# Second-attention scores of eight heads in four row tiles and four banks every second step, in a decoder layer on eight cores

## The chip, the cores and the metric

The kernel runs as one program on the 8 cores of one Trainium2 chip, each with its share of the batch. The time is that of one execution in device microseconds, of the slowest core; no core talks to another.

## What is computed

One decoder layer with the norms behind the sums, on x of 64 x 128 x 256 (batch, tokens, width) in float32. Cut to what matters:

```python
# first attention: 16 heads of 64; softmax over the query axis (axis=2)
q, k, v = (einsum('bsd,hpd->bhsp', x, w) + bias for w, bias in ...)
attn = softmax(einsum('bhqp,bhkp->bhqk', q, k) / 8, axis=2)
x1 = layernorm(x + concat(attn @ v) @ l_w.T + l_b)
# second attention: 16 query heads of 16, 4 key/value heads, over a context
q = (x1 @ Wq).reshape(B, S, 16, 16)
k, v = ((ctx @ W).reshape(B, S, 4, 16) for W in (Wk, Wv))   # each used by 4 heads
scores = q @ k.T * 0.25 + w_t * log1p(abs(ct_i - ct_j)) + (1 - mask) * -1e9   # ct = cumsum(deltas)
x2 = layernorm(x1 + concat(softmax(scores) @ v) @ Wo)
# feed-forward, then five steps of a spiking neuron
y = square(relu(x2 @ W_fc.T)) @ W_proj.T
out = layernorm(x2 + spikes(y) / 5)
```

## The kernel before

**Tiling.** A core has 8 of the 64 sequences, in 4 groups of two (256 tokens, `T`). Each group goes through 8 steps (`STEPS`): in a step of the first attention two of the 16 heads are projected and attended, in a step of the second attention four heads (one of 8 units of the group: 2 sequences, 4 units each), in a step of the feed-forward 128 of the 1,024 hidden columns. Most products are made in three terms of float32r (low x high, high x low, high x high), which `product3` (L351) and `add_product3` (L356) issue; a few are plain float32, which is two records a matmul in the trace.

**Order.** Every engine has an order of its own, written by hand: a loop over 62 steps, and in it a list of `turn(task, n, lag, every)`, which calls the task in step n if its own number, n minus its lag, is due. The groups overlap: while group g+1 is in the first attention (lags 0 to 9), group g is in the second (lags 10 to 20) and group g-1 in the feed-forward (lags 21 to 36). A step opens on TensorE with `scores_self`. Steps 0 to 31 have query/key projections (`qk_proj`), every even one a value projection (`v_proj`); from step 34 nothing of the first attention is left. An engine takes its tasks strictly in the order of its list.

**Banks.** PSUM's eight banks are given out by name, and `use_bank(name, semaphore, count)` makes TensorE wait until the last user of a bank has been read. SS is two banks: columns 0 to 255 for the first attention's scores, 256 to 511 for the second's. HC has the feed-forward's hidden columns in its first half and the first attention's context in the other. PT takes the transposed weights of the second attention, and in steps 1, 3, 5, 7 a projection. QK takes projections, keys and queries of the second attention; Y1 the first attention's output and the transposes of x1; PV the value product, the output product and the transposes of x2; Y2 the feed-forward's output.

**The second attention,** by lag: `x1_transposed` (9, TensorE), `x1_copy` (10, ScalarE), `queries` (10, L485, TensorE), `queries_copy` and `queries_rest` (their high and low parts, ScalarE and VectorE), `keys` (9, L465; the 4 key heads, each 4 times side by side), `keys_copy` and `keys_rest`. `scores_x` (10) makes one unit in each step: two key heads with two query heads each, so two row tiles of 32 rows, each into its own bank of SS. `maxima_x` (L879, VectorE) adds the time bias, writes the scores to p_sb, reduces them to a maximum per row (four instructions a unit) and raises `s2_read`. `exponentials_x` (11, L681, ScalarE), `sums_x` (11, VectorE), `weights_normed` (11, GpSimd, L1003), `weights_T` (12, L509, four transposes into PT), `weights_copy` (12, L688, PT to pT), `weighted_values` (13, every second step, L526, four column tiles), `output_copy`, `heads_out` (17 and 20, L535), `residual_x` and `norm_x`, `x2_transposed` (21). p_sb has two buffers.

**What runs beside it** and is named in the prediction: `maxima_self` and `exponentials_self` (L814, L631; the self scores of a step), `qk_copy` (L620, L622), `context_self` (L425), `attn_out` (L356), `ffn_up` (L351 into HC), `relu` and `hidden_part` (L706, L711), `square`, `h_rest`, `ffn_down`. The waits of the two tasks in question:

```python
use_bank("SS", s2_read, j + 1)                                      # scores_x
use_bank("HC" if h_bank(k) is HC else "QK", h_relu, k + 1)          # ffn_up
```

## Time and profile before

| what | us |
|---|---|
| median of 3 runs (lowest, highest) | 312.97 (311.62, 312.98) |
| the profiled execution | 314.08 |
| its span on the slowest core (core 5) | 311.5 |
| spans of the eight cores | 304.8 to 311.5 |
| busy TensorE, weight loads | 282.6 (91%), 243.5 (78%) |
| busy ScalarE, VectorE, GpSimd | 215.6 (69%), 171.5 (55%), 93.6 (30%) |

The span is from the first to the last instruction of the core; the rest of the execution's own time lies around it. Matmuls are pipelined: one starts some 0.12 us behind another but is shown for about 0.28, so the distance from start to start says what it costs, and a busy TensorE is not one at its peak. The names q_sb, k_sb, bank_y and the like leave out buffer numbers, so q_lo in a row is the low part of the second attention's queries.

### The profile page before, as it was taken

What the parts mean: (1) busy time and instruction counts of PE and PEld (TensorE: products, weight loads), DVE (VectorE), ACT (ScalarE), POOL (GpSimd) and SP (SyncE); (2) the same over time, 40 slices, a digit from 0 to 9 for tenths busy, and PEclk for the clock granted to TensorE, in tenths of its full rate; (3) what the DMA queues carried; (4) which work ended last, traced back from release to release, by engine and by line L of the source; (5) the groups of instructions that cost most, each with busy time, mean ns of one, the idle gap of its engine ahead of it and who ended that gap; (6) DMA issues with size and microseconds to landing.
All of it is one profiled execution on the core that took longest, in us unless ns stands there. A gap on an engine that the chain in (4) does not pass through costs nothing.

```text
span 311.5 us, 6915 instructions; the slowest of 8 cores (304.8 to 311.5 us)
## 1 busy us (share of the span) xinstructions
PE 282.6 (91%) x2360; PEld 243.5 (78%) x2360; DVE 171.5 (55%) x625; ACT 215.6 (69%) x817; POOL 93.6 (30%) x113
## 2 busy tenths in 40 slices
PE   8699999788999999999999999999988988996960
PEld 8698888577887977797888798989866776795950
DVE  2346566764344574463455744734466883765665
ACT  4568787486779866876977777669857758853640
POOL 1023152013225222222553033334340534651430
PEclk9899999997999999999999999999999998998895
DMA  6989621300000020000000100000000000000000
GB/s 114 241 177 335 209 72 49 93 11 2 0 2 1 20 75 29 1 2 0 2 18 3 67 2 2 1 3 0 2 1 2 0 35 2 1 2 34 3 34 34
DMA packets 8962, 13.10 MB, mean 42 GB/s; under 512 B 1888, under 2 KB 3424, under 8 KB 8928
## 3 DMA queue, kind: packets, MB, share of 16 engines
q1 hardware_dynamic: 8928, 12.67, 14.4%
q8 instruction: 19, 0.31, 0.4%
q14 instruction: 15, 0.12, 0.1%
HBM read 11.61 MB, written 1.05 MB: 41 GB/s over the span
## 4 chain that ended last, share of the span: by engine, by line
PE 73%; DVE 12%; ACT 7%; issue 3%; DMA 2%; POOL 1%; SPq 1%; DVEq 0%; ACTq 0%
PE bank_qk L351 18%; PE bank_y L356 13%; PE bank_hc L351 6%; PE bank_scores L415 6%; PE bank_hc L425 5%; PE bank_scores L356 5%; PE bank_pt L509 4%; PE bank_y L351 3%; PE bank_qk L485 3%; DMA pT<-in_weights 2%; ACT p_sb L681 2%; PE bank_pv L526 2%; DVE bn L776 2%; PE bank_pv L535 2%; DVE p_sb L879 2%
## 5 line engine op out<-in xcount | busy, mean ns | idle before, releaser
L979 POOL TENSOR_TENSOR vn<-v_sb,rsum 128x256 f32<-128x256 f32 x32 | 22.7, 710 | 133.9 <-DVE rsum L820 133.9
L681 ACT ACTIVATE p_sb<-p_sb,negmax 128x128 f32<-128x128 f32 x128 | 49.5, 389 | 7.0 <-DVE negmax L879 7.0
L631 ACT ACTIVATE e_sb<-bank_scores,negmax 128x128 f32<-128x128 f32 x128 | 45.4, 372 | 0.7 <-DVE negmax L814 0.5
L879 DVE CUSTOM_DVE_ANT_0 p_sb<-bank_scores,tbias 128x128 f32<-128x128 f32 x128 | 29.5, 287 | 26.5 <-PE bank_scores L356 22.5
L1011 POOL TENSOR_TENSOR h_lo<-h_sb,h_hi 128x256 fp32r<-128x256 f32 x32 | 26.3, 823 | 57.2 <-ACT h_hi L711 21.4
L1003 POOL TENSOR_TENSOR p_sb<-p_sb,rsum 128x512 f32<-128x512 f32 x32 | 33.3, 1039 | 13.8 <-DVE rsum L887 13.8
L814 DVE TENSOR_REDUCE negmax<-bank_scores 128x4 f32<-128x512 f32 x32 | 22.0, 689 | 12.4 <-PE bank_scores L415 12.1
L415 PE MATMUL bank_scores<-q_sb,k_sb 64*128 64x128 f32 x256 | 22.9, 297 | 5.1 <-ACT k_sb L622 3.3
L351 PE MATMUL bank_qk<-x_hi,wqk_lo 128*128 128x256 f32 x112 | 25.5, 309 | 1.6 <-DVE q_lo L869 1.0
L631 ACT ACTIVATION_READ_ACCUMULATOR e_sb<-bank_scores,negmax 128x1 f32 x128 | 26.9, 210 | 0.0
L415 PEld LDWEIGHTS bank_scores<-q_sb,k_sb 64*128 64x128 f32 x256 | 16.9, 186 | 12.0 <-issue 5.9
L706 ACT ACTIVATE relu_sb<-bank_hc 128x256 f32<-128x256 f32 x28 | 10.8, 384 | 19.4 <-PE bank_hc L351 19.1
L681 ACT ACTIVATION_READ_ACCUMULATOR p_sb<-p_sb,negmax 128x1 f32 x128 | 24.1, 188 | 0.0
L351 PE MATMUL bank_qk<-x_hi,wqk_hi 128*128 128x256 f32 x112 | 22.8, 285 | 0.0
L351 PE MATMUL bank_qk<-x_lo,wqk_hi 128*128 128x256 f32 x112 | 22.7, 285 | 0.0
L425 PE MATMUL bank_hc<-e_sb,vn 128*64 128x128 f32 x256 | 21.0, 285 | 0.6 <-ACT relu_sb L706 0.6
L356 PE MATMUL bank_y<-wpj_hi,h_lo 128*128 128x256 f32 x64 | 20.9, 326 | 0.6 <-POOL h_lo L1011 0.5
L834 DVE TENSOR_TENSOR ctx_lo<-bank_hc,ctx_hi 128x256 fp32r<-128x256 f32 x32 | 13.5, 423 | 14.1 <-ACT ctx_hi L638 13.9
L620 ACT ACTIVATE q_sb<-bank_qk,qb_scaled 128x256 f32<-128x256 f32 x28 | 13.5, 482 | 9.8 <-PE bank_qk L351 9.7
L351 PEld LDWEIGHTS bank_qk<-x_hi,wqk_lo 128*128 128x128 f32 x112 | 17.7, 196 | 3.2 <-DVE q_lo L869 1.5
L509 PE MATMUL bank_pt<-ident_sb,p_sb 128*128 128x128 f32 x128 | 20.1, 280 | 0.0
L688 ACT COPY pT<-bank_pt 128x512 f32<-128x512 f32 x32 | 18.8, 589 | 1.7 <-PE bank_pt L509 1.7
(174 smaller groups left out, 775.1 us busy)
## 6 DMA issues: line engine op xcount, KB each, us to landing
pT<-in_weights SPq DMA_DIRECT2D x5, 256.0 KB, 5.4
x_raw<-in_xT SPq DMA_DIRECT2D x4, 256.0 KB, 3.7
c_raw<-in_cT SPq DMA_DIRECT2D x4, 256.0 KB, 2.9
x<-in_weights SPq DMA_DIRECT2D x4, 256.0 KB, 4.6
x_res<-in_x SPq DMA_DIRECT2D x4, 256.0 KB, 2.7
out<-result SPq DMA_DIRECT2D x4, 256.0 KB, 2.0
y_sb<-in_weights SPq DMA_DIRECT2D x3, 256.0 KB, 5.7
vb_sb<-in_v_b SPq DMA_DIRECT2D x4, 128.0 KB, 7.8
```

The costliest lines, as they stand in the source:

```text
L351: last = pe.matmul(dst, w[wp](c), m[mp](c), start=(t == 0), stop=(t == len(terms) - 1))
L356: mm = pe.matmul(dst, w[wp], m[mp], start=first and t == 0, stop=last and t == 2, skip_group_check=True, **tile)
L415: last = pe.matmul(SS[:, hh, tok], k_sb[rows, i % 2, tok], q_sb[rows, i % 2, tok], start=True, stop=True)
L425: last = pe.matmul(HC[rows, T + b * P:T + (b + 1) * P], vn[:, i % 2, b, rows], e_sb[:, i % 2, hh, b, :], start=True, stop=True)
L509: last = pe.transpose(PT[:, h * P:(h + 1) * P], p_sb[:, j % 2, h, :], ident_sb[:, :])
L631: last = act.activation(e_sb[:, i % 2, hh, b, :], SS[:, hh, b * P:(b + 1) * P], ACT.Exp, bias=negmax1[:, i % 2, n:n + 1], accum_out=sums1[ ...
L681: last = act.activation(p_sb[:, j % 2, h, :], p_sb[:, j % 2, h, :], ACT.Exp, scale=-1.0, bias=negmax2[:, j % 2, h:h + 1], accum_out=sums2[ ...
L814: dve.tensor_reduce(negmax1[:, i % 2, :].rearrange("p (h b) -> p h b", h=2), SS[:, :, S1_COLS].rearrange("p h (b q) -> p h b q", b=G), AX. ...
L879: last = dve.tensor_tensor_reduce(p_sb[:, j % 2, h, :], SS[:, h // 2, T + h % 2 * P:T + (h % 2 + 1) * P], tbias[:, g % 2, b, :], -1.0, LAR ...
L979: pool.tensor_tensor(vn[:, i % 2, :, :].rearrange("p b (h d) -> p b h d", h=2), v_sb[:, i // 2 % 2, :, i % 2 * P:(i % 2 + 1) * P].rearrang ...
L1003: pool.tensor_tensor(p_sb[:, j % 2, :, :], p_sb[:, j % 2, :, :], rsum2[:, j % 2, :].unsqueeze(2).to_broadcast([P, REP, P]), ALU.mult)\
L1011: pool.tensor_tensor(h_lo[:, k % H_BUFS, :], h_sb[:, k % H_BUFS, :], h_hi[:, k % H_BUFS, :].bitcast(F32), ALU.subtract).then_inc(h_ready, 1)
```

## The change

The query columns of Wq are put in another order, and each key head is stored twice instead of four times, so that the keys are one product of 128 columns instead of two (`keys`, and half the elements in `keys_copy` and `keys_rest`). `scores_x` makes two units at once, in every second step: four key heads in four row tiles of 32 rows, term by term, into four banks, of which two are HC and PT; it waits for the readers of all three names, and the next users of these banks wait for `s2_read`. The first such block of a group stands behind `v_proj`, the others at the old place. `maxima_quad` reads two units one after the other, and p_sb has four buffers. The queries go through bank SS and stand behind `qk_proj`, the transposes of x1 one step later, `v_proj` ahead of `ffn_up`, and on ScalarE `weights_copy` ahead of `qk_copy`. The exponentials still come one unit a step, unit 2d in the step behind the block and unit 2d+1 in the one behind that.

```diff
+QUADS = UNITS // 2
+P_BUFS = 4
...
-        wq2_sb, wk2_sb = sb("wq2_sb", [DC, D]), sb("wk2_sb", [DC, D])
+        wq2_sb, wk2_sb = sb("wq2_sb", [DC, D]), sb("wk2_sb", [DC, P])
...
-        kz_hi, kz_lo = sb("kz_hi", [2, DC, T], F32R), sb("kz_lo", [2, DC, T], F32R)
+        kz_hi, kz_lo = sb("kz_hi", [2, T], F32R), sb("kz_lo", [2, T], F32R)
...
-        p_sb = sb("p_sb", [2, REP, P])
+        p_sb = sb("p_sb", [P_BUFS, REP, P])
...
+        def s2_out(kv):
+
+            return (HC[:, 0:T], PT[:, 0:T], SS[:, 0, S2_COLS], SS[:, 1, S2_COLS])[kv]
...
-                for t in range(DC):
-                    for c in range(DC):
-                        last = pe.matmul(QK[:, t * T:(t + 1) * T], wk2_sb[:, c, t * P:(t + 1) * P], c_raw[:, c, :],
-                                         start=(c == 0), stop=(c == DC - 1))
+                for c in range(DC):
+                    last = pe.matmul(QK[:, 0:T], wk2_sb[:, c, :], c_raw[:, c, :], start=(c == 0), stop=(c == DC - 1))
...
-                use_bank("QK", q2_evac, g + 1)
+                use_bank("SS", q2_evac, g + 1)
...
-            def scores_x(j):
-
-                g, s = divmod(j, UNITS)
-                b, jp, t = s // KV, s % KV // 2, s % 2
+            def scores_x(d):
+
+                g, s = divmod(d, QUADS)
+                b, t = divmod(s, DC)
...
-                use_bank("SS", s2_read, j + 1)
-                for kvl in range(2):
-                    rows = slice(kvl * HD + jp * 2 * XD, kvl * HD + (jp + 1) * 2 * XD)
-                    tok = slice(b * P, (b + 1) * P)
-                    last = add_product3(SS[:, kvl, S2_COLS], [q[rows, t, tok] for q in (q2_hi, q2_lo)],
-                                        [k[rows, :, t, tok] for k in (kz_hi, kz_lo)], True, True,
-                                        tile_position=(rows.start, 0))
+                use_bank("HC", s2_read, 2 * d + 1)
+                use_bank("PT", s2_read, 2 * d + 1)
+                use_bank("SS", s2_read, 2 * d + 2)
+                tok = slice(b * P, (b + 1) * P)
+                for term, (qp, kp) in enumerate(((q2_lo, kz_hi), (q2_hi, kz_lo), (q2_hi, kz_hi))):
+                    for kv in range(KV):
+                        rows = slice(2 * XD * kv, 2 * XD * (kv + 1))
+                        last = pe.matmul(s2_out(kv), qp[rows, t, tok], kp[rows, :, tok], start=(term == 0),
+                                         stop=(term == 2), skip_group_check=True, tile_position=(rows.start, 0))
                 last.then_inc(s2_mm, 1)
+
+            def scores_x_first(d):
+                if d % QUADS == 0:
+                    scores_x(d)
+
+            def scores_x_more(d):
+                if d % QUADS:
+                    scores_x(d)
...
                 turn(scores_self, n, 1)
-                turn(queries, n, 10, STEPS)
                 turn(context_self, n, 2)
+                turn(x1_transposed, n, 10, STEPS)
                 turn(ffn_down, n, 24)
                 turn(x2_transposed, n, 21, STEPS)
                 turn(heads_out, n, 20, STEPS, 1)
                 turn(weights_T, n, 12)
                 turn(qk_proj, n, 0)
+                turn(queries, n, 10, STEPS)
                 turn(attn_out, n, 2)
-                turn(scores_x, n, 10)
+                turn(scores_x_more, n, 10, 2)
                 turn(keys, n, 9, STEPS)
                 turn(values_and_times, n, 5, STEPS)
+                turn(v_proj, n, 0, 2)
+                turn(scores_x_first, n, 10, 2)
                 turn(ffn_up, n, 21)
                 turn(heads_out, n, 17, STEPS, 0)
                 turn(weighted_values, n, 13, 2)
-                turn(x1_transposed, n, 9, STEPS)
-                turn(v_proj, n, 0, 2)
...
                 turn(values_copy, n, 6, STEPS)
-                turn(x1_copy, n, 10, STEPS)
                 turn(output_copy, n, 20, STEPS, 1)
                 turn(distances, n, 6, STEPS)
                 turn(exponentials_x, n, 11)
-                turn(queries_copy, n, 10, STEPS)
                 turn(time_log, n, 7, STEPS)
                 pieces_turn(weight_hi, n, 1, 1)
                 turn(context_part, n, 2)
+                turn(x1_copy, n, 10, STEPS)
                 turn(x2_part, n, 21, STEPS)
                 turn(exponentials_self, n, 1)
+                turn(weights_copy, n, 12)
                 turn(y_copy, n, 31, STEPS)
                 turn(qk_copy, n, 0)
+                turn(queries_copy, n, 10, STEPS)
                 turn(output_copy, n, 17, STEPS, 0)
                 turn(rsqrt_guess, n, 20, STEPS, 1)
-                turn(weights_copy, n, 12)
...
+            def maxima_quad(d):
+                maxima_x(2 * d)
+                maxima_x(2 * d + 1)
...
-                turn(queries_rest, n, 10, STEPS)
...
-                turn(maxima_x, n, 10)
+                turn(queries_rest, n, 10, STEPS)
+                turn(maxima_quad, n, 10, 2)
...
-    wk = np.broadcast_to(np.asarray(L0_xattn_Wk).reshape(D, KV, 1, XD), (D, KV, REP, XD)).reshape(D, D)
+    wk = np.broadcast_to(np.asarray(L0_xattn_Wk).reshape(D, KV, 1, XD), (D, KV, 2, XD)).reshape(D, P)
+    wq = np.asarray(L0_xattn_Wq).reshape(D, KV, 2, 2, XD).transpose(0, 2, 1, 3, 4).reshape(D, D)
```

**TensorE, step 10,** where the first group's second-attention scores begin (wv: value projection; wait names in brackets are semaphores). Before, from the last matmul of the first attention's output on:

```order
L356 MATMUL bank_y1<-lw_lo,ctx_hi 128x256
L356 MATMUL bank_y1<-lw_hi,ctx_hi 128x256
L356 MATMUL bank_scores<-kz_hi,q2_lo 128x256 [waits exp1,kz_evac,q2_evac]
L356 MATMUL bank_scores<-kz_lo,q2_hi 128x256
L356 MATMUL bank_scores<-kz_hi,q2_hi 128x256
L356 MATMUL bank_scores<-kz_hi,q2_lo 128x256
L356 MATMUL bank_scores<-kz_lo,q2_hi 128x256
L356 MATMUL bank_scores<-kz_hi,q2_hi 128x256
L351 MATMUL bank_y2<-wv_hi,x_lo 128x256 [waits v_evac]
```

And now, from the end of the value projection on:

```order
L357 MATMUL bank_y2<-wv_hi,x_hi 128x256 x2
L507 MATMUL bank_hc<-kz_hi,q2_lo 128x256 [waits qk_evac,cx_evac,q2_evac,kz_evac]
L507 MATMUL bank_pt<-kz_hi,q2_lo 128x256
L507 MATMUL bank_scores<-kz_hi,q2_lo 128x256 x2
L507 MATMUL bank_hc<-kz_lo,q2_hi 128x256
L507 MATMUL bank_pt<-kz_lo,q2_hi 128x256
L507 MATMUL bank_scores<-kz_lo,q2_hi 128x256 x2
L507 MATMUL bank_hc<-kz_hi,q2_hi 128x256
L507 MATMUL bank_pt<-kz_hi,q2_hi 128x256
L507 MATMUL bank_scores<-kz_hi,q2_hi 128x256 x2
L421 MATMUL bank_scores<-q_sb,k_sb 128x128 [waits s2_read,qk_evac]
```

Scores of twelve matmuls instead of six stand between the value projection and the next self scores, which wait for `s2_read` as they did, now with nothing between.

**TensorE, step 38,** in the last group (fc: feed-forward up, pj: feed-forward down, ident: transposes of the weights). Before:

```order
L509 MATMUL bank_pt<-ident_sb,p_sb 128x128 [waits pt_evac,pn_ready]
L509 MATMUL bank_pt<-ident_sb,p_sb 128x128 x3
L356 MATMUL bank_scores<-kz_hi,q2_lo 128x256 [waits s2_read]
L356 MATMUL bank_scores<-kz_lo,q2_hi 128x256
L356 MATMUL bank_scores<-kz_hi,q2_hi 128x256
L356 MATMUL bank_scores<-kz_hi,q2_lo 128x256
L356 MATMUL bank_scores<-kz_lo,q2_hi 128x256
L356 MATMUL bank_scores<-kz_hi,q2_hi 128x256
L351 MATMUL bank_hc<-x2T_hi,wfc_lo 128x256 [waits h_relu]
```

And now:

```order
L523 MATMUL bank_pt<-ident_sb,p_sb 128x128 x3
L507 MATMUL bank_hc<-kz_hi,q2_lo 128x256 [waits s2_read,pt_evac,h_relu]
L507 MATMUL bank_pt<-kz_hi,q2_lo 128x256
L507 MATMUL bank_scores<-kz_hi,q2_lo 128x256 x2
L507 MATMUL bank_hc<-kz_lo,q2_hi 128x256
L507 MATMUL bank_pt<-kz_lo,q2_hi 128x256
L507 MATMUL bank_scores<-kz_lo,q2_hi 128x256 x2
L507 MATMUL bank_hc<-kz_hi,q2_hi 128x256
L507 MATMUL bank_pt<-kz_hi,q2_hi 128x256
L507 MATMUL bank_scores<-kz_hi,q2_hi 128x256 x2
L357 MATMUL bank_hc<-x2T_hi,wfc_lo 128x256 [waits s2_read]
```

The block waits for `pt_evac`, and the feed-forward product behind it, which waited for `h_relu` alone, waits for `s2_read`.

## Rows read from the trace of the kernel before

**Rows 1.** The page: the chain that ended last, shares of the span by engine

```profile
PE 73%; DVE 12%; ACT 7%; issue 3%; DMA 2%; POOL 1%; SPq 1%; DVEq 0%; ACTq 0%
```

**Rows 2.** Windows: us from the start: length, busy us of each engine, PEclk, DMA share, GB/s

```profile
59.30:143.87 84.57, 80.92 (x703) 68.44 (x702) 43.32 (x184) 61.84 (x253) 22.00 (x27) 0.98 0.07 22
143.87:222.64 78.77, 78.48 (x696) 67.81 (x693) 39.54 (x166) 61.46 (x244) 27.80 (x34) 1.00 0.03 10
222.64:283.00 60.36, 54.76 (x430) 44.59 (x426) 39.98 (x173) 41.53 (x157) 23.79 (x25) 0.97 0.02 6
```

**Rows 3.** Timeline of TensorE, step 16: start, us, instruction, count, [idle before]

```profile
103.29 0.28 PE L356 MATMUL bank_y<-lw_hi,ctx_hi 128*128 128x256 f32 x1
103.50 0.39 PE L356 MATMUL bank_scores<-kz_hi,q_lo 32*128 32x256 f32 x2
103.73 0.28 PE L356 MATMUL bank_scores<-kz_lo,q_hi 32*128 32x256 f32 x2
103.84 0.28 PE L356 MATMUL bank_scores<-kz_hi,q_hi 32*128 32x256 f32 x2
104.06 0.50 PE L351 MATMUL bank_qk<-wv_hi,x_lo 128*128 128x256 f32 x2
...
105.69 0.49 PE L415 MATMUL bank_scores<-q_sb,k_sb 64*128 64x128 f32 x4
```

**Rows 4.** Timeline of TensorE, step 17: keys, output product, value product in column tiles

```profile
110.18 1.99 PE L465 MATMUL bank_qk<-c_raw,wk_sb 128*128 128x256 f32 x8
112.01 1.03 PE L535 MATMUL bank_pv<-wo_sb,o2T 128*128 128x256 f32 x4
112.97 0.64 PE L526 MATMUL bank_pv<-pT,vpad 128*32 128x256 f32 x8
```

**Rows 5.** Waits of TensorE: who for whom, us in total, times, longest us

```profile
PE bank_y L472 <- DVE x L797: 1.9, 2, 1.6
PE bank_scores L415 <- DVE negmax L879: 1.8, 3, 1.1
...
PE bank_qk L351 <- DVE q_lo L869: 1.0, 2, 0.8
```

**Rows 6.** Timeline of TensorE, start of the first group (steps 9 to 12)

```profile
58.71 0.66 PE L472 MATMUL bank_y<-ident_sb,x 128*128 128x128 f32 x4 [1.59 <-DVE x L797]
59.30 0.71 PE L415 MATMUL bank_scores<-q_sb,k_sb 64*128 64x128 f32 x8
...
73.32 0.71 PE L415 MATMUL bank_scores<-q_sb,k_sb 64*128 64x128 f32 x8 [1.13 <-DVE negmax L879]
```

**Rows 7.** Timeline of all engines, step 27

```profile
188.49 0.47 ACT L620 ACTIVATE q_sb<-bank_qk,qb_scaled 128x256 f32<-128x256 f32 x1 [0.83 <-PE bank_qk L351]
...
189.65 0.50 PE L351 MATMUL bank_hc<-x2T_hi,wfc_lo 128*128 128x256 f32 x2
189.77 0.29 DVE L879 CUSTOM_DVE_ANT_0 p_sb<-bank_scores,tbias 128x128 f32<-128x128 f32 x1 [1.84 <-PE bank_scores L356]
...
190.41 0.28 DVE L879 CUSTOM_DVE_ANT_0 p_sb<-bank_scores,tbias 128x128 f32<-128x128 f32 x1
...
190.55 0.64 PE L526 MATMUL bank_pv<-pT,vpad 128*32 128x256 f32 x8
...
190.66 0.38 ACT L706 ACTIVATE relu_sb<-bank_hc 128x256 f32<-128x256 f32 x1 [0.85 <-PE bank_hc L351]
```

**Rows 8.** Timeline of ScalarE and TensorE, steps 38 and 39

```profile
259.92 0.59 ACT L688 COPY pT<-bank_pt 128x512 f32<-128x512 f32 x1 [0.43 <-PE bank_pt L509]
...
260.37 0.50 PE L351 MATMUL bank_hc<-x2T_hi,wfc_lo 128*128 128x256 f32 x2
...
261.38 0.39 ACT L706 ACTIVATE relu_sb<-bank_hc 128x256 f32<-128x256 f32 x1 [0.87 <-PE bank_hc L351]
...
264.61 0.38 ACT L706 ACTIVATE relu_sb<-bank_hc 128x256 f32<-128x256 f32 x1
```

**Rows 9.** Windows: steps 27 and 28 (columns as in rows 2)

```profile
184.46:199.67 15.21, 15.21 (x138) 13.24 (x138) 8.84 (x38) 11.41 (x48) 4.69 (x6) 1.00 0.01 2
```

More of the change, by code:

```diff
@@ L161, in decoder_layer @@
         q2_hi, q2_lo = sb("q2_hi", [DC, T], F32R), sb("q2_lo", [DC, T], F32R)
-        p_sb = sb("p_sb", [2, REP, P])
-        negmax2, sums2, rsum2 = (sb(n, [2, REP]) for n in ("negmax2", "sums2", "rsum2"))
+        p_sb = sb("p_sb", [P_BUFS, REP, P])
+        negmax2, sums2, rsum2 = (sb(n, [P_BUFS, REP]) for n in ("negmax2", "sums2", "rsum2"))
         pT = sb("pT", [4, REP * P])
@@ L481, in queries @@
                 pe.wait_ge(x1t_evac, g + 1)
[L482 removed]
+                use_bank("SS", q2_evac, g + 1)
                 for t in range(DC):
                     for c in range(DC):
[L485 removed]
+                        last = pe.matmul(SS[:, t, S2_COLS], wq2_sb[:, c, t * P:(t + 1) * P], x1T[:, c, :],
                                          start=(c == 0), stop=(c == DC - 1))
                 last.then_inc(q2_mm, 1)
[L489 to L492 removed]
+            def scores_x(d):
+                g, s = divmod(d, QUADS)
+                b, t = divmod(s, DC)
                 if s == 0:
@@ L508, in weights_T @@
                 for h in range(REP):
-                    last = pe.transpose(PT[:, h * P:(h + 1) * P], p_sb[:, j % 2, h, :], ident_sb[:, :])
+                    last = pe.transpose(PT[:, h * P:(h + 1) * P], p_sb[:, j % P_BUFS, h, :], ident_sb[:, :])
                 last.then_inc(pt_mm, 1)
@@ L514, in weighted_values @@
                 g, r = divmod(m, UNITS // 2)
-                b, jp = divmod(r, 2)
+                b, t = divmod(r, 2)
                 pe.wait_ge(pt_evac, 2 * m + 2)
@@ L521, in weighted_values @@
                     pe.wait_ge(o2_evac, G * g + 1)
-                for t in range(DC):
+                for pair in range(KV // 2):
                     for kvl in range(2):
-                        kv = 2 * t + kvl
+                        kv = 2 * pair + kvl
                         rows = slice(2 * XD * kv, 2 * XD * (kv + 1))
                         last = pe.matmul(PV[rows, b * T:(b + 1) * T],
-                                         vpad[:, g % 2, b, kv, XD * (1 - jp):XD * (3 - jp)],
-                                         pT[:, (2 * m + t) % 4, kvl * T:(kvl + 1) * T], start=(jp == 0),
-                                         stop=(jp == 1), tile_position=(0, rows.start), skip_group_check=True)
+                                         vpad[:, g % 2, b, kv, XD * (1 - t):XD * (3 - t)],
+                                         pT[:, (2 * m + pair) % 4, kvl * T:(kvl + 1) * T], start=(t == 0),
+                                         stop=(t == 1), tile_position=(0, rows.start), skip_group_check=True)
                 last.then_inc(pv_mm, 1)
@@ L662, in keys_copy @@
                 act.wait_ge(kr_mm, g + 1)
-                act.wait_ge(s2_mm, past(UNITS * g))
+                act.wait_ge(s2_mm, QUADS * g)
                 for jl in range(2):
-                    last = act.mul(kz_hi[:, jl, :, :], QK[:, :].rearrange("p (t k) -> p t k", t=DC),
-                                   kmask_sb[:, jl:jl + 1])
+                    last = act.mul(kz_hi[:, jl, :], QK[:, 0:T], kmask_sb[:, jl:jl + 1])
                 last.then_inc(kz_part, 1)
@@ L674, in queries_copy @@
                 act.wait_ge(q2_mm, g + 1)
-                act.wait_ge(s2_mm, past(UNITS * g))
-                act.copy(q2_hi[:, :, :], QK[:, :].rearrange("p (t q) -> p t q", t=DC)).then_inc(q2_part, 1)
+                act.wait_ge(s2_mm, QUADS * g)
+                act.copy(q2_hi[:, :, :], SS[:, :, S2_COLS]).then_inc(q2_part, 1)
             def exponentials_x(j):
+                u = j % P_BUFS
                 act.wait_ge(s2_read, j + 1)
                 for h in range(REP):
-                    last = act.activation(p_sb[:, j % 2, h, :], p_sb[:, j % 2, h, :], ACT.Exp, scale=-1.0,
-                                          bias=negmax2[:, j % 2, h:h + 1], accum_out=sums2[:, j % 2, h:h + 1])
+                    last = act.activation(p_sb[:, u, h, :], p_sb[:, u, h, :], ACT.Exp, scale=-1.0,
+                                          bias=negmax2[:, u, h:h + 1], accum_out=sums2[:, u, h:h + 1])
                 last.then_inc(exp2, 1)
@@ L1077 @@
         "l_b": np.asarray(L0_attn_l_b).reshape(D),
-        "wq2": tiles(L0_xattn_Wq),
+        "wq2": tiles(wq),
         "wk2": tiles(wk),
```

25 lines of the change are left out of this document (12 added, 13 removed).

## The prediction

> **What bounds the kernel now.** I began with the chain that ended last [rows 1]: TensorE carries 73% of it, VectorE 12%, ScalarE 7%. Then the stretches of the program [rows 2], cut where steps 10, 22 and 32 begin (a step is one turn of the order table; it opens with its self scores). From 59.30 to 222.64 us TensorE has work nearly all of the time (80.92 of 84.57 us, then 78.48 of 78.77), ScalarE 61.84 and 61.46. So up to step 32 a microsecond of TensorE work taken away is a microsecond won, unless a new wait takes its place. From there to 283 us, where nothing is left of the first attention's projections, TensorE is busy for 54.76 of 60.36 us, and the reader must see there who waits for whom: that part is a ring of ScalarE, TensorE and VectorE. All sums are made against the profiled execution, 314.08 us (span 311.5); the median of the three runs is 312.97, 1.1 lower, and the forecast is given on that median. About 0.5% (1.6 us) is what a measurement of this kernel can tell from no change.
>
> **The scores.** One step's block before is six matmuls [rows 3]: two at 103.50, two at 103.73, two at 103.84, and the next instruction at 104.06. The two row tiles already run side by side, so the block costs 0.56 us, not six times 0.12. Going into it costs 0.09 more: the matmul ahead starts at 103.29, and 0.21 passes instead of the 0.12 between its like. Per step 0.65 us. After the change the four tiles of two steps stand in one block. No row shows four row tiles. Bounds: nothing more than two further starts (rows of a pair have one printed start), 0.65 us in all; or the tiles pair by pair, three more spacings of 0.11, 0.98 us. I take the first, with 0.01 for the extra starts, since its nearest row, four column tiles of the value product [rows 4], puts eight matmuls of 256 columns into 0.64 us, which in a row at 0.12 would need 0.96. So every second step sheds 0.64 us. Steps 11, 13, ... 31, 11 of them, lie where TensorE is the bound: **-7.0 us**. The other side of the bound would leave -3.4.
> On this the Trainium skill, page TensorE: Matmul & The Clock Gate, Part 3, gives four row tiles a speedup of 3.07, not 4. By that, an estimate, each of the three terms would take a third longer, some 0.1 us a block and 1.1 us over these 11; no row here shows it.
>
> **The keys.** Eight records take 1.83 us [rows 4], 110.18 to 112.01; four are left, about 0.91, so -0.92. At steps 17 and 25 this is on the path: **-1.8 us**. At 9 and 33 the next thing waits for the norm of x1 on VectorE anyway: nothing. The shorter copies (ScalarE, VectorE) are off the path: nothing; without the norm's cover they would be worth half a microsecond each.
>
> **Waits that go.** Self scores wait for the four reductions that read the same banks, 1.8 us in three places [rows 5], all at the end of odd steps, which now have no second-attention scores. Of the longest (1.13, step 11, [rows 6]) about 0.5 comes back: the ring self scores, maximum, four exponentials, query/key copy then sets the step. **-1.3**. At the start of a group [rows 6] the transposes of x1 wait 1.59 for x1; now self scores (0.71) and the context product of much the same length go first, 1.4 in that wait. The query/key product waits 0.8 for the rest of the queries in the same bank [rows 5], with 0.1 of entry; now it stands ahead. First group: -1.4 and -0.9. Second group, where what is left of the two sums in rows 5 (0.3 and 0.2) lies, with their entries: -0.8. Third: nothing. Together **-3.1**.
>
> **Waits that come, up to step 31.** Reductions begin 0.12 us after TensorE may go on (189.65 to 189.77), follow each other by 0.21, and the last of four ends at 190.69 [rows 7]. So the first four, which free banks HC and PT, are over 1.1 us after the block with the signal, all eight after 1.95. What covers that? In ordinary even steps the value projection, 1.63 us [rows 3]: 104.06 to 105.69, then feed-forward up, 0.90 [rows 7], 189.65 to 190.55. Steps 22, 24, 28, 30: covered. Steps 12, 14, 16, 20 have no feed-forward: 0.32 each, 1.3. The first block of a group comes behind the value projection: at steps 10 and 18 nothing covers, 1.95 each, 3.9; at step 26 feed-forward up waits 1.1 for bank HC. Sum **+6.3**. The value projection waits for nothing new; VectorE's copy of its result stands behind the eight reductions, but is wanted over 3 us later. The copy of the transposed weights on ScalarE now stands ahead of the query/key copy; in full steps it falls into an idle stretch there (0.83 us before q_sb, [rows 7]), else it fills the ring to 4.5 us, about what TensorE has to do.
> Up to step 31: -7.0 - 1.8 - 1.3 - 3.1 + 6.3 = **-6.9 us**.
>
> **From step 32.** No value projection is left to cover anything. Queued behind the wait is feed-forward up, and behind that ReLU and square on ScalarE, and behind those the next exponentials (ScalarE takes them in that order). Take step 38 [rows 8]: copy of weights from 259.92 to 260.51, ReLU at 261.38, so 0.87 idle after the copy and 0.43 before it. After the change the score block waits for that copy (it needs bank PT), then: signal 0.06 (an estimate, half of what lies between 189.65 and 189.77), block 0.56, start of the reductions 0.12, four of them 0.93, signal 0.08, feed-forward up until ReLU can start 1.01 (260.37 is the place of that product, ReLU 261.38; the like with 189.65 and 190.66 in [rows 7] is 1.01). That is 2.76 us idle after the copy, against 1.30 in both places: +1.46. The odd step in between is full on ScalarE and gives nothing back (ReLU follows the copy directly at 264.61). Steps 32, 34, 38 and 40 pay this; at step 36 the chain of the second norm is longer, where the four further reductions ahead of it cost what its own wait absorbs: nothing. 4 x 1.46 = **+5.8 us**. Bounds: 0.3 a step if copies turn out to come earlier (+1.2), or 2.4 where the eight reductions also hold the norm at step 36 (+8.5).
>
> **Sum.** -6.9 + 5.8 = -1.1; with the small gains on ScalarE and VectorE in the key copies (0.5 at most over the last group, where ScalarE is in the ring) -1.6: 312.5 for the profiled execution, **311.4 us** on the median. The terms' bounds give 308 to 315 for this case.
>
> **Rivals.**
> A, the late waits are covered and most of the gain stays. TensorE would reach the block before ScalarE's exponentials are through, and what is waited for falls under them. For it: 0.43 us of idle before the copy [rows 8] show that TensorE is late there, not ScalarE. Against: the block now waits for the copy itself. With +1.2 in place of +5.8: 306.8 us.
> B, the other side: ScalarE becomes the bound in the full steps 22 to 31. Its busy time in two such steps is 11.41 of 15.21 us [rows 9]. ReLU is issued behind the value projection there, so ScalarE stands idle for about 2.5 us ahead of it (the projection's 1.63 and the 0.85 of [rows 7]); with 0.8 to 1.1 elsewhere that is 14.7 to 15.0, against TensorE's new 14.57. It decides where the idle time before ReLU passes 3 us. Then two steps take 15.7 instead of 14.57: 5 x 1.13 = +5.7, **317.1 us**. The Trainium skill, page TensorEngine Tiling (Array Packing), Performance Considerations, says that after a fourfold speedup on TensorE the copy out of PSUM may become the bottleneck, and the reads of PSUM are what this rival and my own late waits turn on.
> C, the change doesn't do what it says: four tiles run as two pairs. 0.33 more for 11 blocks up to step 31 and 4 later: +5.0, 316.4 us. The four column tiles of [rows 4] speak against it.
>
> **Chances.** My case 0.50 (308 to 315: of it 0.23 faster by over 0.5%, 0.22 within, 0.05 slower), A 0.22 (faster), B 0.20 (0.16 slower, 0.04 within, as half of it would leave 314), C 0.08 (0.05 slower, 0.03 within). Faster 0.45, within 0.5% 0.29, slower 0.26. The range reaches from A's value less its spread, 306, to B's, 317.
>
> **What would show it.** Right: score blocks of 12 matmuls with starts in three bunches of four, 16 of them at about 0.57 us; self scores waiting some 1.9 us behind two of them; feed-forward up waiting for negmax at steps 26, 32, 34, 38, 40, about 1 us each; step 22 reached some 3 to 5 us sooner after step 10's start, step 32 about 7 us sooner than 222.64 and most of that gone by step 42. Wrong: starts in pairs (C); a busy ScalarE with TensorE idle between 144 and 216 us (B); no idle ScalarE beyond 1.5 us before ReLU after 216 us (A). The forecast is wrong above all if the late waits have another size than 1.46.

## The result, and the profile after

| | median us (lowest to highest) | executions |
|---|---|---|
| before | 312.73 (311.62 to 312.98) | 4 |
| after the change | 326.22 (325.77 to 327.05) | 4 |
| ratio | 1.044, 95% interval 1.041 to 1.047 | |

The change made the kernel 4.4% slower; the forecast was 311.4 us, its range 306 to 317. Ratios, here and below, are of the means of fast executions; the medians of e3, e6, e10 and e11 also hold one slow execution each. The chain that ended last, on the page after (answers to [rows 1]), has lost TensorE's share to ScalarE and to issue time:

```profile
PE 52%; ACT 22%; DVE 13%; issue 8%; DMA 3%; POOL 1%; SPq 1%; DVEq 0%; ACTq 0%
```

The same stretches as in [rows 2] (there core 5), after the change (core 3; from step 10, 22 and 32; the third runs here to the end of the span):

```profile
58.38:145.57 87.19, 76.96 (x703) 65.65 (x703) 44.07 (x194) 62.05 (x258) 21.97 (x27) 0.98 0.10 21
145.57:224.78 79.21, 74.69 (x692) 65.06 (x688) 39.68 (x165) 58.73 (x243) 27.55 (x34) 1.00 0.06 10
224.78:323.90 99.12, 69.25 (x534) 59.53 (x534) 57.12 (x212) 52.06 (x188) 31.83 (x35) 0.89 0.03 12
```

TensorE's work did get less, 80.92 to 76.96 us and 78.48 to 74.69. None of it became time: idle time took its place, and a little more. Where each step stands is best read from the starts of the self scores. Medians over the eight cores, in us, before and after:

| | 9 | 10 | 11 | 12 | 13 | 14 | 15 | 16 | 17 | 18 | 19 | 20 | 21 | 22 to 31 | 32 to end |
|---|---|---|---|---|---|---|---|---|---|---|---|---|---|---|---|
| before | 8.16 | 8.70 | 5.30 | 6.12 | 6.70 | 6.14 | 5.72 | 6.14 | 8.77 | 8.69 | 5.70 | 7.05 | 7.98 | 78.8 | 87.5 |
| after | 5.04 | 12.28 | 4.53 | 6.56 | 6.67 | 6.90 | 4.51 | 6.74 | 6.96 | 10.83 | 6.05 | 7.47 | 8.28 | 79.2 | 98.9 |

So 3.1 us are won in step 9, 4.3 lost in steps 10 to 21, 0.4 in 22 to 31, and **11.4 from step 32 on**. The block itself is as intended. TensorE's timeline in step 28:

```profile
198.40 0.28 PE L362 MATMUL bank_y<-lw_hi,ctx_hi 128*128 128x256 f32 x1
198.61 0.38 PE L507 MATMUL bank_hc<-kz_hi,q_lo 32*128 32x256 f32 x1
198.61 0.38 PE L507 MATMUL bank_pt<-kz_hi,q_lo 32*128 32x256 f32 x1
198.62 0.38 PE L507 MATMUL bank_scores<-kz_hi,q_lo 32*128 32x256 f32 x2
...
198.96 0.28 PE L507 MATMUL bank_scores<-kz_hi,q_hi 32*128 32x256 f32 x2
...
199.17 0.50 PE L357 MATMUL bank_qk<-wv_hi,x_lo 128*128 128x256 f32 x2
```

Four tiles start together, and twelve matmuls take 0.56 us, what six took before [rows 3]. The trouble is in the waits of TensorE (who for whom, us in total, times, longest):

```profile
PE bank_hc L357 <- DVE negmax L894: 7.1, 6, 1.6
PE bank_scores L421 <- DVE negmax L894: 5.4, 6, 2.1
...
PE bank_qk L458 <- ACT k_sb L637: 2.2, 3, 0.8
...
PE bank_qk L470 <- ACT k_sb L637: 1.6, 3, 0.7
```

The first is feed-forward up behind the reductions, the second self scores behind them; the last two, values and keys, wait for bank QK. [Rows 5] had 1.8 us for the second. On ScalarE the idle time ahead of ReLU doubled:

```profile
L721 ACT ACTIVATE relu_sb<-bank_hc 128x256 f32<-128x256 f32 x28 | 10.8, 386 | 38.7 <-PE bank_hc L357 38.5
```

It had been 19.4 us in the page before. Three places show how this looks. In steps 13 and 14 (TensorE, then both engines):

```profile
84.90 0.28 PE L362 MATMUL bank_y<-lw_hi,ctx_hi 128*128 128x256 f32 x1
85.67 0.29 PE L458 MATMUL bank_qk<-wv_sb,c_raw 128*128 128x64 f32 x1 [0.49 <-ACT k_sb L637]
...
91.45 0.61 ACT L703 COPY pT<-bank_pt 128x512 f32<-128x512 f32 x1
...
91.58 0.28 PE L362 MATMUL bank_y<-lw_hi,ctx_hi 128*128 128x256 f32 x1
...
92.16 0.35 PE L507 MATMUL bank_hc<-kz_hi,q_lo 32*128 32x256 f32 x1 [0.30 <-ACT pT L703]
```

Step 13 has no score block any more, and yet takes 6.67 us as against 6.70: values and times are written to bank QK, wait for the query/key copy, and start 0.77 behind the attention output. Before, the score block stood in that wait, and they started 0.21 behind it. In step 14 the block of four tiles waits for the copy out of bank PT, 0.37 us beyond the usual gap. Late in the kernel, step 38 (TensorE's and ScalarE's timelines, answering to [rows 8]):

```profile
266.35 0.60 PE L523 MATMUL bank_pt<-ident_sb,p_sb 128*128 128x128 f32 x4
268.01 0.35 PE L507 MATMUL bank_hc<-kz_hi,q_lo 32*128 32x256 f32 x1 [1.07 <-issue]
...
269.67 0.51 PE L357 MATMUL bank_hc<-x2T_hi,wfc_lo 128*128 128x256 f32 x2 [1.04 <-DVE negmax L894]
...
267.35 0.56 ACT L703 COPY pT<-bank_pt 128x512 f32<-128x512 f32 x1
270.69 0.38 ACT L721 ACTIVATE relu_sb<-bank_hc 128x256 f32<-128x256 f32 x1 [2.78 <-PE bank_hc L357]
```

ScalarE stands idle for 2.78 us between its copy and ReLU: the block waits for the copy (268.01), feed-forward up for the reductions (269.67), ReLU for feed-forward up.

### The profile page after: what moved, and what is told of

The parts are those of the page before. It is cut to its first block, busy times and chain, and to the rows that moved or that the text cites. A ratio compares the mean times of both kernels' runs of the same rounds, so it can differ in the third digit from the quotient of the medians.

```text
span 323.6 us, 6899 instructions; the slowest of 8 cores (319.8 to 323.9 us)
## 1 busy us (share of the span) xinstructions
PE 273.0 (84%) x2344; PEld 237.4 (73%) x2344; DVE 170.1 (53%) x625; ACT 210.7 (65%) x817; POOL 93.6 (29%) x113
## 4 chain that ended last, share of the span: by engine, by line
PE 52%; ACT 22%; DVE 13%; issue 8%; DMA 3%; POOL 1%; SPq 1%; DVEq 0%; ACTq 0%
PE bank_qk L357 11%; PE bank_y L362 9%; ACT e_sb L646 6%; PE bank_hc L357 6%; ACT p_sb L696 5%; PE bank_scores L421 4%; PE bank_hc L431 4%; DVE p_sb L894 4%; DMA pT<-in_weights 3%; PE bank_pt L523 3%; PE bank_scores L489 2%; PE bank_y L357 2%; PE bank_hc L507 2%; DVE bn L791 2%; ACT relu_sb L721 2%
## 5 line engine op out<-in xcount | busy, mean ns | idle before, releaser
L926 DVE TENSOR_TENSOR h_sb<-relu_sb 128x256 f32<-128x256 f32 x24 | 11.7, 485 | 20.6 <-ACT relu_sb L721 20.5
L357 PE MATMUL bank_hc<-x2T_hi,wfc_lo 128*128 128x256 f32 x56 | 13.8, 328 | 9.9 <-DVE negmax L894 7.0
L362 PE MATMUL bank_y<-lw_hi,ctx_lo 128*128 128x256 f32 x64 | 19.5, 305 | 0.8 <-DVE ctx_lo L849 0.8
```

Source lines behind the costliest of these rows:

```text
L357: last = pe.matmul(dst, w[wp](c), m[mp](c), start=(t == 0), stop=(t == len(terms) - 1))
L362: mm = pe.matmul(dst, w[wp], m[mp], start=first and t == 0, stop=last and t == 2, skip_group_check=True, **tile)
```

## The experiments

All are read by the same stretches (us, medians over the eight cores of the one profiled execution, between the starts of the self scores of the steps named). What each kernel is stands with it.

| kernel | median us | ratio to before, 95% interval | 9 | 10 to 22 | 22 to 32 | 32 to end |
|---|---|---|---|---|---|---|
| before | 312.73 | | 8.2 | 83.0 | 78.8 | 87.5 |
| after | 326.22 | 1.044 (1.041 to 1.047) | 5.0 | 87.3 | 79.2 | 98.9 |
| e1_late_banks | 316.68 | 1.011 (1.007 to 1.016) | 5.0 | 87.3 | 79.2 | 89.2 |
| e2_one_unit | 315.93 | 1.007 (1.005 to 1.010) | 5.0 | 85.6 | 79.9 | 88.2 |
| e3_keys_only | 316.39 | 1.006 (1.002 to 1.009) | 8.2 | 84.4 | 78.3 | 88.4 |
| e4_v_at_end | 326.95 | 1.042 (1.037 to 1.046) | 5.0 | 84.5 | 82.8 | 97.9 |
| e5_copy_back | 335.20 | 1.068 (1.063 to 1.073) | 5.0 | 91.4 | 82.2 | 99.2 |
| e6_warm_late | 324.57 | 1.033 (1.028 to 1.038) | 5.0 | 87.2 | 79.2 | 97.4 |
| e7_before_high | 308.08 | 0.981 (0.976 to 0.986) | 8.2 | 81.1 | 76.5 | 86.3 |
| e8_start_alone | 312.17 | 0.993 (0.990 to 0.996) | 5.0 | 84.8 | 78.2 | 87.6 |
| e9_copy_ahead | 320.56 | 1.026 (1.018 to 1.033) | 5.0 | 88.7 | 80.6 | 90.1 |
| e10_qk_users_later | 317.41 | 1.011 (1.007 to 1.015) | 5.0 | 88.5 | 78.9 | 90.0 |
| e11_both | 320.94 | 1.024 (1.020 to 1.028) | 5.0 | 90.1 | 79.7 | 91.1 |

The runs came in three sets, each beside its own runs of the kernel before (medians 313.68, 313.61 and 313.09), and the ratios are to those.

**e1_late_banks: are the held banks the late loss?** In the last group (`LATE` is its first block) banks QK and Y1, free by then, take the place of HC and PT; the block before it, of step 32, has QK in place of HC.

```diff
+        def quad_out(d, kv):
+            if d >= LATE and kv < 2:
+                return (QK, Y1)[kv][:, 0:T]
+            return QK[:, 0:T] if d == LATE - 1 and kv == 0 else s2_out(kv)
...
-                use_bank("HC", s2_read, 2 * d + 1)
+                use_bank("QK" if d >= LATE - 1 else "HC", s2_read, 2 * d + 1)
```

> The change, but from step 32 on the blocks write to banks that are free there (QK in place of HC from step 32, Y1 in place of PT from step 34). Theory A (the held banks cost what step 32 to the end lost, 98.9 against 87.4 us from the self scores of step 32 to the end): feed-forward up no longer waits for the reductions, and the last stretch falls to 88 to 92 us, the time to 316 to 320. Theory B (the new order of the tasks costs it, not the banks): stretch stays above 96 us, time at 324 or more.

The part from step 32 fell from 98.9 to 89.2, and nothing else moved. So 9.7 of the 11.4 us come from feed-forward up and the block waiting for each other's banks. What the clock costs there (e6) is part of them: between 217 and 285 us the changed kernel had 7 to 10 us at half clock on each core, e1 0 to 1.3.

**e2_one_unit, e3_keys_only: the change taken apart.** e2 keeps all but the four tiles: one unit a step into the two banks of SS. e3 keeps of that the smaller keys, with the orders of before (the four buffers of p_sb, and the scores issued term by term, stay too). Of e2:

```diff
-                    for kv in range(KV):
+                    for kv in (2 * half, 2 * half + 1):
...
-                turn(scores_x_more, n, 10, 2)
+                turn(scores_x_more, n, 10)
...
-                turn(maxima_quad, n, 10, 2)
+                turn(maxima_x, n, 10)
```

> The change with its order of tasks, its four buffers and its keys, but the scores of one unit in every step (two row tiles, bank SS alone) as before. Theory A (the blocks of eight heads are the cause): the kernel before is reached or beaten, 305 to 312 us; steps 22 to 32 take 77 to 79 us, the stretch from step 32 to the end 86 to 89. Theory B (the order of tasks is the cause): 320 us or more, with ScalarE idle ahead of ReLU in even steps as in the change.

> The kernel before with the keys projected once and nothing else of the change (its order of tasks, one unit a step). Both theories: 0.9 us less at steps 17 and 25, nothing at 9, up to 0.9 at 33: 310.5 to 312 us, steps 10 to 22 in 82.1 and 22 to 32 in 77.9 us. If the copies of half the size matter for ScalarE, up to 1 us more.

Both came out above what was expected, by 4 us. The changed kernel less e2 is what the four tiles cost: +1.7 in steps 10 to 22, -0.7 in 22 to 32, +10.7 from 32. The keys alone win nothing: step 17 takes 8.77 us as before, since the transposes of x1 that follow wait for the norm (e3, core 3, TensorE):

```profile
113.87 1.13 PE L470 MATMUL bank_qk<-c_raw,wk_sb 128*128 128x256 f32 x4
...
117.57 0.66 PE L476 MATMUL bank_y<-ident_sb,x 128*128 128x128 f32 x4 [1.14 <-DVE x L809]
```

Step 10 of e3 even takes 10.25 against 8.70: at the end of step 9 TensorE waits 2.47 us for the norm (core 3), and its clock is granted at half (1.2 GHz) for 3.4 to 5.2 us of step 10 on all eight cores.

**e4_v_at_end: the value projection back at the step's end.**

```diff
-                turn(v_proj, n, 0, 2)
                 turn(scores_x_first, n, 10, 2)
                 turn(ffn_up, n, 21)
...
                 turn(weighted_values, n, 13, 2)
+                turn(v_proj, n, 0, 2)
```

> The change with the value projection back at the end of the step, behind feed-forward up. Theory A1 (in steps 22 to 31 what costs is ReLU behind the value projection, so that ScalarE starts late): the wait of feed-forward up for bank HC (1.1 us) takes the place of the projection's 1.5 ahead of it, ScalarE's idle time before ReLU stays about 2.0 of 2.5 us, and the stretch from 22 to 32 changes by -2 to +1 us. Theory A2 (the wait for the reductions costs where nothing covers it): the wait of 1.1 us is now bare in all five even steps, and the stretch gets 3 to 5 us longer; steps 10 and 18 win 1.5 each, since the projection covers the eight reductions there.

Steps 22 to 32 grew by 3.6: there the bare wait of feed-forward up for bank HC costs about 1 us in each even step, and the projection ahead of it is what covers it, as the prediction had it. Steps 10 to 22 fell by 2.8: 0.6 in each of steps 10 and 18, where 1.5 had been expected, and the rest in 11 and 19, which no half-clock stretch reaches there on any core. The two stretches nearly cancel in the whole.

**e5_copy_back: ScalarE's copy of the weights in its old place.**

```diff
-                turn(weights_copy, n, 12)
                 turn(y_copy, n, 31, STEPS)
                 turn(qk_copy, n, 0)
...
                 turn(rsqrt_guess, n, 20, STEPS, 1)
+                turn(weights_copy, n, 12)
```

> The changed kernel with one line of ScalarE's order put back: the copy of the transposed weights stands again behind the query/key copy and the copy of the attention output. In the changed kernel steps 10 to 22 take 87.3 us, 4.3 more than before. Theory S (part of this is ScalarE's ring: exponentials of the second scores that come late, then the weights copy, and only behind these the query/key copy for which the next self scores wait): the query/key copy comes 0.6 us sooner in even steps 12 to 20, whose excess (0.4 to 0.8 us each) goes for the most part: steps 10 to 22 at 84.5 to 85.8. From step 32 the score blocks that wait for bank PT wait longer, +0.3 to +1 (98.9 before this edit). In all 322 to 325 us against 326.2. Theory P (the excess is TensorE's own, the bare wait behind the block): steps 10 to 22 stay at 87.0 to 87.6, and the whole at 326 to 328.

Neither theory: 4.1 us worse in steps 10 to 22, 3.0 in 22 to 32. In step 14 the block now waits 1.02 us for that copy, against 0.30 (core 3, ScalarE and TensorE):

```profile
88.16 0.50 ACT L637 ACTIVATE k_sb<-bank_qk,qkb_sb 128x256 f32<-128x256 f32 x1
...
88.52 0.62 ACT L703 COPY pT<-bank_pt 128x512 f32<-128x512 f32 x1
...
89.23 0.35 PE L507 MATMUL bank_hc<-kz_hi,q_lo 32*128 32x256 f32 x1 [1.02 <-ACT pT L703]
```

Bank PT ties the block to ScalarE's order: the copy starts 0.71 us later in the step than before this edit, and step 14 is 0.72 longer.

**e6_warm_late: what the clock costs.** Four matmuls of ones behind each of the last five blocks.

```diff
                 last.then_inc(s2_mm, 1)
+                if d >= QUADS * (GROUPS - 1) - 1:
+                    keep_warm(4)
```

> The changed kernel with four small matmuls of ones behind each of the last five score blocks (steps 31 on), 0.16 us each at the full clock, 0.66 us a block, most of it inside the wait of feed-forward up for the reductions. Theory K (of the 11.4 us that the part from step 32 has lost, some 3 to 5 are stretches of 3.4 to 6.8 us at the half level of the clock, four per core, which came with the new idle time of TensorE): these stretches go or halve, the part from step 32 falls from 98.9 to 94 to 96, the whole to 321 to 323.5 us. Theory W (the half-clock stretches lie where TensorE is not what is waited for, so the loss is the held banks alone): the part stays at 98.5 to 100.5, the whole at 326 to 328.

The part fell by 1.5, between the two. After the change each core had 27 to 35 us at half clock, against 12 to 25 before; between 217 and 285 us it was 7 to 10 us, against 1 to 5 before, and in e6 nothing. Steps 32, 36, 38 and 40 got shorter by 0.57, 0.63, 0.19 and 0.49, 1.9 in all (from start to start of the weights' transposes); 0.8 came back behind step 42. What such a stretch does stands in step 40 of the changed kernel, where feed-forward up (six matmuls) takes 1.45 to the next product instead of 0.82:

```profile
278.52 0.80 PE L357 MATMUL bank_hc<-x2T_hi,wfc_lo 128*128 128x256 f32 x2 [1.04 <-DVE negmax L894]
279.12 0.63 PE L357 MATMUL bank_hc<-x2T_lo,wfc_hi 128*128 128x256 f32 x2
...
280.21 0.38 ACT L721 ACTIVATE relu_sb<-bank_hc 128x256 f32<-128x256 f32 x1 [3.46 <-PE bank_hc L357]
```

**e7_before_high: does TensorE's work count at all?** The kernel before with the high x high product of the second scores alone; the two products with a low part are left out.

```diff
-                    last = add_product3(SS[:, kvl, S2_COLS], [q[rows, t, tok] for q in (q2_hi, q2_lo)],
-                                        [k[rows, :, t, tok] for k in (kz_hi, kz_lo)], True, True,
-                                        tile_position=(rows.start, 0))
+                    last = pe.matmul(SS[:, kvl, S2_COLS], q2_hi[rows, t, tok], kz_hi[rows, :, t, tok], start=True, stop=True,
+                                     skip_group_check=True, tile_position=(rows.start, 0))
```

> The kernel before, its second scores computed with the product of the high parts alone: the two products with a low part are left out, so each block is two matmuls in place of six, about 0.23 us less a step on TensorE, and no wait, bank or order is touched. Theory P (TensorE's work is what counts up to step 32, as the prediction took it): 21 blocks in steps 10 to 31, 0.23 each, -4.8 us, steps 10 to 22 at 80.2 and 22 to 32 at 76.6; late steps -0.5 at most; whole 307.5 to 309 us beside 312.7. Theory S (every step has a ring over ScalarE and VectorE of nearly the same length, and takes up what TensorE gives): -1 to -2 up to step 32, whole 311 to 312.5 us.

Theory P holds: 0.17 to 0.27 us less in nearly every step from 11 on, 1.9 and 2.3 in the two stretches, the ratio 0.981 (step 10 is 0.4 longer, with half clock on some cores). The window of steps 22 to 32 (core 3), beside [rows 2]:

```profile
142.20:218.60 76.40, 76.10 (x656) 65.44 (x653) 39.65 (x166) 61.20 (x244) 27.80 (x34) 1.00 0.05 10
```

TensorE was the bound, then, and to price work taken from it at its full length was sound wherever nothing waits behind it. Step 17 kept its 8.77 here too.

**e8_start_alone: keys and start, nothing else.** e2 with the value projection and the copy of the weights in their old places.

> The kernel before with the keys projected once and the start of a group as in the change (self scores and context product ahead of x1's transposes, queries into the scores' banks behind the query/key product), but one unit of two row tiles a step as before, the value projection at the step's end and the copy of weights in its old place. Theory M (the gain at the start of a group is real, -3.1 at steps 9 to 10, and what the moves gave back, +1.2 in steps 10 to 22 and +1.6 in 22 to 32, came from the value projection ahead of feed-forward up and the copy of weights ahead of the query/key copy): 9 to 10 at 5.0, 10 to 22 at 83.5 to 84.5, 22 to 32 at 78.0 to 78.8, the end 87.5 to 88.5; whole 309.5 to 311.5 us, under both kernels. Theory N (the moves at a group's start only shift the wait into the next step): 9 to 10 at 5.0 but 10 to 22 at 85.5 or more, whole 313 to 316 us.

With 312.17 us this is, of the versions that leave nothing out, the one below both kernels, 0.7% (0.4 to 1.0) below before. Theory M was right in 22 to 32 and at the end; in 10 to 22 the 84.8 lies between M (83.5 to 84.5) and N (85.5 or more), and the whole between the two as well. The pairs of steps say what the new start of a group is worth: 9 and 10 take 16.22 instead of 16.86, 17 and 18 take 16.83 instead of 17.46, 25 and 26 take 19.03 instead of 19.54. That is 1.8 us with the keys, and not 4.9. What was saved ahead of x1's transposes comes back as two waits (core 3, step 10, TensorE), and the transposes themselves still wait 1.24:

```profile
61.88 1.97 PE L489 MATMUL bank_scores<-x1T,wq_sb 128*128 128x256 f32 x8 [0.55 <-ACT e_sb L644]
65.34 0.38 PE L505 MATMUL bank_scores<-kz_hi,q_lo 32*128 32x256 f32 x2 [0.79 <-DVE q_lo L881]
```

The queries now share their banks with the self scores, whose exponentials ScalarE must end first; and the 0.8 us for the rest of the queries is only moved, from the query/key product to the first scores.

e2 beside e8 prices the two moves that are left, the value projection ahead of feed-forward up and the copy of the weights ahead of the query/key copy: 0.8 us in steps 10 to 22, 1.7 in 22 to 32, 0.6 from 32. With one unit a step they only cost; the four tiles need them (e4, e5).

**e9_copy_ahead, e10_qk_users_later, e11_both: can the waits be taken out?** All three on top of e1; e9 has the first edit, e10 the second, e11 both.

```diff
+                turn(weights_copy, n, 12)
                 turn(exponentials_self, n, 1)
-                turn(weights_copy, n, 12)
```
```diff
-                turn(keys, n, 9, STEPS)
-                turn(values_and_times, n, 5, STEPS)
...
                 turn(weighted_values, n, 13, 2)
+                turn(keys, n, 9, STEPS)
+                turn(values_and_times, n, 5, STEPS)
```

> e1_late_banks with one more edit: ScalarE copies the transposed weights ahead of the exponentials of self-attention, not behind them. Theory T (in an ordinary even step the block of four tiles waits for this copy, since it needs bank PT: in step 14 of the changed kernel the last attention-output matmul starts at 91.7 and the block at 92.16, 0.37 us late, while the transposes had been done since 89.7): that wait goes, 0.37 in steps 12, 14, 16, 20 and some 0.3 in 22, 24, 30; steps 10 to 22 fall from 87.3 to 85.6 to 86.1, steps 22 to 32 from 79.2 to 78.2 to 78.7, the whole from 316.7 to 314 to 315. Theory R (the 0.5 us by which the exponentials of self-attention come later makes something else late: the context product of the next step): the two stretches keep 87.0 to 87.6 and 79.0 to 79.8, the whole 316 to 318.

> e1_late_banks with one more edit: the products that are written to bank QK and stood behind the score block, values and times (steps 13, 21, 29) and keys (steps 17, 25), now stand behind the weighted values. Theory Q (the block that left the odd steps had covered the wait for this bank, which ScalarE's query/key copy reads: in step 13 the gap ahead of values and times grew from 0.21 to 0.77, and the step is 6.67 us long against 6.70 before, though 0.64 of work is gone): 0.5 us comes back in each of these five steps; 13 at 6.1 to 6.2, 10 to 22 from 87.3 to 85.6 to 86.2, 22 to 32 from 79.2 to 77.9 to 78.5, the whole from 316.7 to 313.5 to 315. Theory R (the wait only moves: to the weighted values, or to the next self scores, which need the same copy): step 13 stays above 6.5, the stretches at 87.0 or more and 79.0 or more, the whole 316 to 318.

> e1_late_banks with both edits, of e9_copy_ahead and e10_qk_users_later. Theories T and Q together: steps 10 to 22 at 83.8 to 84.8, steps 22 to 32 at 77.0 to 77.8, the end at 89.2 as in e1_late_banks, the whole 311 to 313 us, so at or just below the kernel before: with the late banks mended and both waits gone, the four tiles are worth 1 to 2 us up to step 32 beside one unit a step. If the two edits do not add up, because ScalarE's ring then sets the steps (query/key copy to self scores), 10 to 22 stays above 85.3 and 22 to 32 above 78.2, the whole above 314.

Theory T fell: e9 is slower, by more than R had it too. Step 14 has 6.96 us as against 6.90, and steps 13, 16, 17 and 18 are 0.3 to 0.6 longer than in e1, step 26 is 1.0 longer. The copy is done early there, and the block waits all the same, now for the exponentials of the self scores, which read the other two of its banks (SS):

```profile
91.58 0.59 ACT L715 COPY pT<-bank_pt 128x512 f32<-128x512 f32 x1
...
93.34 0.23 ACT L658 ACTIVATION_READ_ACCUMULATOR e_sb<-bank_scores,negmax 128x1 f32 x1
...
93.72 0.35 PE L519 MATMUL bank_hc<-kz_hi,q_lo 32*128 32x256 f32 x1 [0.33 <-ACT e_sb L658]
```

The block needs both, in whichever order ScalarE does them. e10 says yes and no. Steps 21 and 29 are 0.97 us shorter each, 25 is 0.31 and 13 is 0.51 shorter, so the wait for bank QK was what had eaten their gain. In step 17 it only moved: the output product, which now comes where the keys stood, waits 0.64 for its own input (core 3). But step 14 is 0.57 longer (ScalarE copies the values first in its step, gets them later, and starts its exponentials 0.99 instead of 0.43 us into the step), and steps 17, 18 and 26 are 0.4, 0.7 and 1.3 longer: the keys are copied later too, and in step 18 the queries wait 1.04 instead of 0.38 for the self scores' exponentials. e11 has about the sum of both losses.

## Why the prediction was wrong, point by point

Two parts of the sum failed. Up to step 31 it had -6.9 us and the kernel took 1.6 more, 8.5 off; from step 32 it had +5.8 and the kernel took 11.4, 5.6 off. The first alone would have made the forecast 319.9, the second alone 317.0.

**The bound.** TensorE bounds steps 10 to 31: shown by e7, -0.23 us a step for 0.23 us of work in all of them but 10 and 17.

**The scores, -7.0, and the waits that go, -1.3.** The block's size was right, 0.56 us for twelve matmuls; the estimate from the Trainium skill (page TensorE: Matmul & The Clock Gate, Part 3), that four row tiles gain 3.07 and a block would take 0.1 more, does not show here. The count was wrong. Against e2, steps 11, 15, 19, 23, 27 and 31 shed 0.5 to 1.2 us each, 5.1 in all (19 taken without its half-clock stretch), with the waits for reductions that went counted in. Steps 13, 17, 21, 25 and 29 shed 0.0 to 0.1: behind the block stood a product for bank QK that has to wait for ScalarE's copy, and the block had been its cover (e10; at step 17 taking this wait away brought another). The working asked what would cover the new waits, but not what the old block covered; that is 5 x 0.64 = 3.2 us.

**The keys, -1.8.** Nothing at step 17 and 0.4 at 25 (e3). The reason was given at steps 9 and 33 (the norm of x1 is waited for) and holds at 17 as well, where the wait for the norm is 1.14 (e3) and the second place in [rows 5] had 0.3.

**The start of a group, -3.1.** Step 9 got shorter by 3.1, but step 10 took most of it back; the start and the keys together are worth 1.8 us (e8), not 4.9. The part of the sum that let the wait for the rest of the queries go was wrong: the first scores wait for them too.

**The waits that come, +6.3 up to step 31.** The bare waits at steps 10 and 18 are right (2.1 measured, 1.95 in the sum), and so are steps 22, 28 and 30 (no difference to e2) and 26 (+0.9, 1.1 in the sum). Step 24, taken as covered, costs 0.44 beside e2. Steps 12, 14, 16 and 20 cost 0.42, 0.76, 0.60 and 0.43 beside e2, not 0.32: the block also waits for bank PT and for the self scores' exponentials (e5, e9). And the idle time of TensorE at 10 and 18 was followed by half clock: step 11 has 3.98 us on cores without it and up to 6.35 with it, step 19 has 4.5 and 6.06. The two moves that e2 has and e8 has not, 2.5 us up to step 31, stood in the sum at nothing.

**From step 32, +5.8.** This is where the kernel lost most: +11.4, of which the banks held by the block are 9.7 (e1). The mechanism was right, and so was what ScalarE idles at step 38 after the change: 2.76 us forecast, 2.78 measured. Wrong was what it was set against. [Rows 8] are of core 5, whose clock was at half from 255.6 to 259.0 us, just ahead of that step's copy; there ScalarE idled 0.43 and 0.87, together 1.30. On the six cores at full clock in that step the copy follows at once and only the second wait is left (core 3, before, ScalarE):

```profile
253.71 0.56 ACT L688 COPY pT<-bank_pt 128x512 f32<-128x512 f32 x1
254.81 0.39 ACT L706 ACTIVATE relu_sb<-bank_hc 128x256 f32<-128x256 f32 x1 [0.53 <-PE bank_hc L351]
```

So the step's term is 2.78 - 0.53 = 2.25, not 1.46, and 2.4 is what the step took. Between the starts of the weights' transposes, medians over cores: 32 +2.5, 33 to 35 +1.4, 36 +2.4 (37 gives 0.5 back), 38 +2.4 (39 is 0.5 shorter, in e2 too), 40 and 41 +3.2. Step 36 had been put at nothing, with 2.4 as its bound, and the bound is what it took, 0.6 of it by the clock (e6): feed-forward up waits 1.60 for reductions, and the transposes of x2 come 6.9 us behind those of the weights, before 5.0 (core 3):

```profile
256.50 0.35 PE L507 MATMUL bank_hc<-kz_hi,q_lo 32*128 32x256 f32 x1 [0.72 <-issue]
...
258.73 0.50 PE L357 MATMUL bank_hc<-x2T_hi,wfc_lo 128*128 128x256 f32 x2 [1.60 <-DVE negmax L894]
...
262.05 0.60 PE L476 MATMUL bank_pv<-ident_sb,x 128*128 128x128 f32 x4
```

About 1.9 us are the clock (e6), a term that the sum did not have. One step on one core was taken for all.

**The rivals.** A (late waits covered) and C (tiles in pairs) are out; the 0.43 us that spoke for A came of the half-clock stretch. B had its place in part: in steps 22 to 31 ScalarE waited for ReLU's input, but its 5.7 on top of the -3.0 that my sum has there (five blocks, one set of keys, the wait at 26) would be +2.7, and they took 0.4; against e2 they even gained 0.7. ScalarE was no busier there (58.73 us, before 61.46), and a busy ScalarE was B's sign. Of the rule that B drew on in the Trainium skill (page TensorEngine Tiling (Array Packing), Performance Considerations: after a fourfold speedup the copy out of PSUM may be the bottleneck) the trace shows a sharper form: no engine that reads PSUM is full (ScalarE 58.73 of 79.21 us), but their reads hold the banks, and TensorE waits for banks.

**Still open.** Of steps 10 to 22, +4.3: the keys alone are put at +1.4 by e3 (all of it in step 10, the one with the half-clock stretch), the moves at +1.2, the four tiles at +1.7. Which of these would be left at full clock throughout was not tried.

## What to carry to other kernels

A block that goes away may have stood in a wait: for each step that loses work, look at what the next instruction waits for, as carefully as for each step that gets some. A product that spreads over more banks inherits the readers of every one of them, as a wait ahead of it and as a wait for the next user of each; here two borrowed banks cost 10 us where their own users were the ring that set the time; up to step 31, where TensorE had a projection to put in between, the blocks' waits and savings came to 1 us more than one unit a step (e2). Look at more than one core before a wait is read off a row: the one that I read followed a stretch at half clock. Price the last part of a pipeline step by step, since there nothing is left to fill a gap.
